# ScalarE copies y, the last inputs of a chunk are placed in two halves, the carry is moved amid the softplus, and queue order and head are rearranged

### What is the reference?

```python
def _forward(x, ln_w, ln_b, w_xproj, w_dt, b_dt, A_log, Dp, w_out):
    mu = jnp.mean(x, axis=-1, keepdims=True)
    var = jnp.var(x, axis=-1, keepdims=True)
    xn = (x - mu) / jnp.sqrt(var + EPS) * ln_w + ln_b
    proj = xn @ w_xproj
    dtr = proj[..., :DT_RANK]
    B_ssm = proj[..., DT_RANK:DT_RANK + N_STATE]
    C_ssm = proj[..., DT_RANK + N_STATE:]
    delta = jax.nn.softplus(dtr @ w_dt + b_dt)
    A = -jnp.exp(A_log)
    def step(h, inp):
        dt, bt, xt, ct = inp
        dA = jnp.exp(dt[..., None] * A)
        h = dA * h + (dt * xt)[..., None] * bt[:, None, :]
        return (h, jnp.einsum('bdn,bn->bd', h, ct))
    ...
    return (y + x * Dp) @ w_out
x = x + _forward(_layernorm(x), ...)      # 32 sequences of 512 tokens, 256 channels, 64 states
s = jnp.einsum('btd,dm->btm', _layernorm(x), Win) + bin_
h = jax.nn.relu(s[..., None] * W1 + b1)
g = jnp.einsum('btmh,mh->btm', h, W2) + b2
x = x + jnp.einsum('btm,md->btd', g, Wout) + bout
```

### What was edited?

ScalarE takes over the copy of the sums of y to SBUF, right after it has placed the inputs of its slot, and the transpose of y waits for the addition before it. The inputs of a chunk's last unit are placed by two instructions of 64 channels each, with a signal of its own for the second, which the scan of slot 4 (slot 12 for the second chunk) and TensorE's next input matmul wait for. On GpSimd the first half of the carry comes before the last two operations of the softplus. On the queue the load of delta's first half goes ahead of the store of the output, and that of the second half ahead of the write of B. In the head, only two weight loads are waited for at the start, the other two come at the end of the first steps; the first chunk's inputs are all made in slot 15 of step -1; and three small waits and loads change places. Lines without a change are cut.

```diff
@@ -69,7 +69,7 @@
     EPS = 1e-5
-    WEIGHT_LOADS = 4
+    WEIGHT_LOADS = 2
     LEAD, LAG = 3, 2
@@ -80,7 +80,7 @@
     DX_REST, DELTA_FIRST = 9, 8
-    FIRST_INPUTS = (4, 4, 5, 6, 8, 9, 11, 12)
+    FIRST_INPUTS = (15,) * 8
@@ -191,17 +191,18 @@
          setup_dve, setup_act, setup_done, a_split, a_written, a_loaded, ffn_setup, ffn_biased, diag_made,
-         ffn_ready) = (
+         ffn_ready, late_weights) = (
             sig(name, 0) for name in (
 ...
                 "c_zeroed", "setup_dve", "setup_act", "setup_done", "a_split", "a_written", "a_loaded", "ffn_setup",
-                "ffn_biased", "diag_made", "ffn_ready"))
+                "ffn_biased", "diag_made", "ffn_ready", "late_weights"))
 ...
         input_placed = sig("input_placed", 16)
+        rest_placed = sig("rest_placed", 2)
         first_placed = [sig(f"first_placed{p}", 0) for p in range(2)]
@@ -362,6 +363,9 @@
                .then_inc(softplus_steps.handle, 1)
+
+        def softplus_end(eng, st):
+
             eng.wait_ge(*st.of(softplus_steps, OLD, 4))
             eng.tensor_tensor(sp_t[:, :, :], sp_t[:, :, :], sp_c[:, :, :], ALU.add).then_inc(softplus_steps.handle, 1)
@@ -420,10 +424,8 @@
             sp.dma_start(per_row_sb[:, :], per_row).then_inc(per_row_loaded.handle, 16)
-            loads = [sp.dma_start(dst, src).then_inc(weights_loaded.handle, 16) for dst, src in (
-                (x_proj_sb[:, :], x_proj), (wdt_sb[:, :], dt_proj), (out_proj_sb[:, :], out_proj),
-                (bout_sb[:, :], bout.to_broadcast([P, D])))]
-            assert len(loads) == WEIGHT_LOADS
+            sp.dma_start(x_proj_sb[:, :], x_proj).then_inc(weights_loaded.handle, 16)
+            sp.dma_start(wdt_sb[:, :], dt_proj).then_inc(weights_loaded.handle, 16)
@@ -512,14 +514,15 @@
                 write_b(Step(-2))
+                next_x(Step(-2))
                 load_a()
-                next_x(Step(-2))
                 load_b(Step(-1), 0)
 ...
                 write_delta(Step(-2))
-                sp.wait_ge(rows_zeroed.handle, 2)
+                sp.wait_ge(rows_zeroed.handle, 1)
                 load_dx(Step(-1), 0)
                 sp.wait_ge(*Step(-1).of(delta_written, 1))
+                sp.wait_ge(rows_zeroed.handle, 2)
                 load_delta(Step(0), 0, 0)
@@ -529,6 +532,8 @@
                 write_b(Step(0))
+                sp.dma_start(out_proj_sb[:, :], out_proj).then_inc(late_weights.handle, 16)
+                sp.dma_start(bout_sb[:, :], bout.to_broadcast([P, D])).then_inc(late_weights.handle, 16)
@@ -544,18 +549,18 @@
                 load_dx(st, 1)
+                sp.wait_ge(*st.of(delta_written, 1))
+                load_delta(Step(r + 1), 0, 0)
                 if is_tile(r - 2):
 ...
                     sp.dma_start(out[(r - 2) * P:(r - 1) * P, :], y_out[:, :]).then_inc(out_stored.handle, 16)
-                sp.wait_ge(*st.of(delta_written, 1))
-                load_delta(Step(r + 1), 0, 0)
                 if is_tile(r + 2):
 ...
                     write_delta(st)
+                load_delta(Step(r + 1), 0, 1)
                 if is_tile(r + LEAD):
                     write_b(Step(r + 1))
-                load_delta(Step(r + 1), 0, 1)
@@ -574,7 +579,7 @@
                 if last_chunk(st, k) and s == 1:
-                    pe.wait_ge(*st.of(input_placed, 0, UNITS))
+                    pe.wait_ge(*st.of(rest_placed, 0, 1))
                 if st.r == 0 and k == 0 and s == 0:
@@ -596,6 +601,8 @@
                     pe.wait_ge(*st.of(input_placed, 0, 8 * k + s))
+                    if s == 0:
+                        pe.wait_ge(*st.of(rest_placed, 0, k))
                 if s == 0:
@@ -622,6 +629,7 @@
                 pe.wait_ge(*st.of(y_copied, 0, k - 1))
+                pe.wait_ge(*st.of(z_made, -1, k))
                 if k == 0:
@@ -648,6 +656,8 @@
                     pe.wait_ge(a_loaded.handle, 16 * G)
+                if r == 1:
+                    pe.wait_ge(late_weights.handle, 16 * WEIGHT_LOADS)
                 if r == LAG:
@@ -768,10 +778,13 @@
                     act.wait_ge(*st.of(carried, 0, 2 * k + 2))
-                act.activation(state[:, (k + 1) % 2, :, 1 + 2 * G * s:1 + 2 * G * (s + 1)],
-                               filled[:, :].rearrange("p (t d) -> p d t", t=2 * G),
-                               ACT.Copy)\
-                   .then_inc(first_placed[0].handle if first_chunk(st, k) else input_placed.handle, 1)
+                placed = first_placed[0] if first_chunk(st, k) else input_placed
+                parts = 2 if s == UNITS - 1 else 1
+                for part in range(parts):
+                    ch = slice(part * (P // parts), (part + 1) * (P // parts))
+                    act.activation(state[:, (k + 1) % 2, ch, 1 + 2 * G * s:1 + 2 * G * (s + 1)],
+                                   filled[:, :].rearrange("p (t d) -> p d t", t=2 * G)[:, ch, :],
+                                   ACT.Copy).then_inc((rest_placed if part else placed).handle, 1)
@@ -817,10 +830,21 @@
                                .then_inc(r_made.handle, 1)
+                        for c in range(2):
+                            if slot == y_slot(st, c, 0) and is_chunk(2 * r + c - 2):
+                                copy_y(st, c)
                         if s == PLACE_C:
 ...
+
+            def copy_y(st, k):
+
+                act.wait_ge(*st.of(y_summed, 0, k - 1))
+                act.wait_ge(*st.of(y_turned, 0, k - 2))
+                sums = y_ps if 2 * st.r + k - 2 < CHUNKS - 1 else input_ps
+                act.activation(y_tok[:, :].rearrange("p (g q) -> p g q", g=G),
+                               sums[:, 0:P].rearrange("p (q g) -> p g q", g=G), ACT.Copy).then_inc(y_copied.handle, 1)
@@ -952,9 +976,6 @@
                     for s in range(UNITS):
-                        for c in range(2):
-                            if UNITS * k + s == y_slot(st, c, 0) and is_chunk(2 * r + c - 2):
-                                copy_y(st, c)
                         if is_chunk(2 * r + k):
@@ -963,6 +984,8 @@
                                 dve.wait_ge(*st.of(input_placed, 0, 8 * k))
+                            if s == UNITS // 2:
+                                dve.wait_ge(*st.of(rest_placed, 0, k))
                             if s % 4 == 0:
@@ -973,17 +996,9 @@
                         run_finish(finish, st, UNITS * k + s)
-                if r == -1:
+                if r == -2:
 ...
-
-            def copy_y(st, k):
-
-                dve.wait_ge(*st.of(y_summed, 0, k - 1))
-                dve.wait_ge(*st.of(y_turned, 0, k - 2))
-                sums = y_ps if 2 * st.r + k - 2 < CHUNKS - 1 else input_ps
-                dve.tensor_copy(y_tok[:, :].rearrange("p (g q) -> p g q", g=G),
-                                sums[:, 0:P].rearrange("p (q g) -> p g q", g=G)).then_inc(y_copied.handle, 1)
@@ -1015,6 +1030,7 @@
                         softplus_sum(dve, st)
+                        softplus_end(dve, st)
                 if is_tile(r + OLD) and slot == (dx_slot(st) + 1 if first_of_all(st) else DX_REST):
@@ -1160,9 +1176,13 @@
                 carry(st, 0, 0)
+                if old and r >= 0:
+                    softplus_end(pool, st)
                 carry(st, 0, 1)
 ...
                     rest_of_delta(pool, st)
+                if r == LAG:
+                    pool.wait_ge(late_weights.handle, 16 * WEIGHT_LOADS)
                 if is_tile(r - 2):
```

### What does the profiler show before the change?

The page is one execution under the profiler, slowest core; times in us unless marked ns, Lnnn a source line. Parts: engine busy times, 40 slices in busy tenths (PEclk is TensorE's granted clock), DMA queues, the critical chain, the costliest instruction groups (busy, mean ns, idle before and its releaser), DMA issues.

```text
span 790.8 us, 16970 instructions; the slowest of 8 cores (786.5 to 790.8 us)
## 1 busy us (share of the span) xinstructions
PE 662.9 (84%) x6560; PEld 346.0 (44%) x6560; DVE 697.4 (88%) x587; ACT 657.2 (83%) x990; POOL 541.2 (68%) x334
## 2 busy tenths in 40 slices
PE   2267989898899989899898988989898989899895
PEld 2222444444444545344453544444444444444363
DVE  6449999989999998989899899999989999999991
ACT  3258989798989989798998989898898989798933
POOL 7619578795959789594968969595966959521310
PEclk9996999999999999999999999999999999999996
DMA  3332121222222222222221222221222122221000
GB/s 85 79 90 77 44 59 56 62 66 57 75 53 70 62 54 67 51 80 47 71 61 55 64 58 73 52 75 50 62 67 57 58 56 72 50 68 37 24 15 14
DMA packets 72145, 46.94 MB, mean 59 GB/s; under 512 B 56057, under 2 KB 62650, under 8 KB 71994
## 3 DMA queue, kind: packets, MB, share of 16 engines
q1 hardware_dynamic: 72066, 45.87, 21.1%
HBM read 34.11 MB, written 11.73 MB: 58 GB/s over the span
## 4 chain that ended last, share of the span: by engine, by line
POOL 45%; issue 18%; PE 15%; ACT 9%; DVE 6%; SPq 4%; DMA 3%; ACTq 0%; POOLq 0%; DVEq 0%
PE y_ps L642 6%; DVE state L969 5%; POOL sp_c L352 4%; POOL sp_c L363 4%; POOL sp_t L366 4%; POOL sp_c L361 4%; POOL rstd L1144 3%; POOL delta_parts_sb L380 3%; POOL sp_c L354 3%; POOL dx_parts_sb L388 3%; POOL x L1170 3%; POOL sp_t L375 3%; POOL root_diag L1148 3%; ACT decay L784 3%; PE input_ps L603 3%
## 5 line engine op out<-in xcount | busy, mean ns | idle before, releaser
L969 DVE TENSOR_TENSOR_SCAN state<-decay,state 128x1040 f32<-128x1040 f32 x256 | 612.7, 2426 | 30.8 <-POOL state L1111 17.0
L771 ACT ACTIVATE state<-input_ps 128x1024 f32<-128x1024 f32 x248 | 276.9, 1117 | 60.6 <-PE input_ps L603 57.1
L642 PE MATMUL y_ps<-state,c_cols 128*32 128x128 f32 x3968 | 281.2, 411 | 31.0 <-DVE y_tok L985 27.8
L784 ACT ACTIVATE decay<-exponent_ps 128x1024 f32<-128x1024 f32 x252 | 261.9, 1039 | 7.3 <-PE exponent_ps L584 6.4
L584 PE MATMUL exponent_ps<-delta_rows,a_rows 128*128 128x256 bf16 x1008 | 158.8, 282 | 41.7 <-ACT decay L784 28.8
L642 PEld LDWEIGHTS y_ps<-state,c_cols 128*32 128x32 f32 x3968 | 124.9, 120 | 117.2 <-issue 86.1
L603 PE MATMUL input_ps<-dx_rows,b_rows 128*128 128x512 bf16 x504 | 160.3, 401 | 0.3 <-ACT state L771 0.2
L584 PEld LDWEIGHTS exponent_ps<-delta_rows,a_rows 128*128 128x128 bf16 x1008 | 89.3, 101 | 117.4 <-ACT decay L784 84.7
L1111 POOL COPY state<-state 128x64 f32<-128x64 f32 x56 | 19.9, 372 | 135.5 <-DVE state L969 135.5
L603 PEld LDWEIGHTS input_ps<-dx_rows,b_rows 128*128 128x128 bf16 x504 | 29.3, 98 | 110.3 <-issue 84.6
L899 ACT ACTIVATE hidden<-post_ps,hidden_bias,per_row_sb 128x128 f32<-128x128 f32 x120 | 50.1, 494 | 1.3 <-PE post_ps L739 0.9
(11 more groups left out here) (131 smaller groups left out, 641.1 us busy)
## 6 DMA issues: line engine op xcount, KB each, us to landing
b_rows<-b_parts SPq DMA_DIRECT2D x128, 72.0 KB
dx_rows<-dx_parts SPq DMA_DIRECT2D x128, 72.0 KB
delta_rows<-delta_parts SPq DMA_DIRECT2D x256, 36.0 KB
b_parts<-b_parts_sb SPq DMA_DIRECT2D x64, 48.0 KB, 1.9
dx_parts<-dx_parts_sb SPq DMA_DIRECT2D x64, 48.0 KB, 2.0
delta_parts<-delta_parts_sb SPq DMA_DIRECT2D x32, 96.0 KB, 2.2
x_in<-in_x SPq DMA_DIRECT2D x16, 128.0 KB, 2.3
x_res<-in_x SPq DMA_DIRECT2D x16, 128.0 KB, 2.2
```

The lines of the kernel that those rows point to most:

```text
L642: last = mm(y_ps[32 * g:32 * g + 32, 0:P], c_cols[:, kp, t, :], state[:, kp, :, 1 + G * (2 * s + n) + g], start=(s == 0 and n == 0), stop= ...
L771: act.activation(state[:, (k + 1) % 2, :, 1 + 2 * G * s:1 + 2 * G * (s + 1)], filled[:, :].rearrange("p (t d) -> p d t", t=2 * G), ACT.Copy)\
L784: act.activation(decay[:, s % 4, :, 1:W], exponent_of(st, k, s)[:, :].rearrange("p (d t) -> p d t", t=TC), ACT.Exp).then_inc(decay_made.ha ...
L969: dve.tensor_tensor_scan(stretch, decay[:, s % 4, :, :].rearrange("p d t -> p (d t)"), stretch, 0.0, ALU.mult, ALU.add).then_inc(scanned.h ...
```

### What were the times without the change?

| what | value |
|---|---|
| time, median of 3 | 791.98 us |
| the profiled execution's own time; its span on the slowest core | 792.61 us; 790.8 us |
| VectorE busy | 697.4 us (88%), of it 612.7 in 256 scans of 2426 ns |
| TensorE busy | 662.9 us (84%) |
| ScalarE busy | 657.2 us (83%), of it 276.9 in 248 placements of 1117 ns |
| GpSimd busy | 541.2 us (68%) |
| idle just before the scans | 30.8 us, of it 17.0 released by the carry (line 1111) |
| granted TensorE clock, mean by core | 0.962 to 0.978 |

### What was expected?

It took VectorE to bound the steady stretch: 17 us of carry wait plus 9 us of copies gives 26, of which 19 stay; with 4 us from the head the sum is 23 us, so 769 us, range 759 to 781.

### What happened to the run time?

Slower: a run takes 1.3% more time than it did.

The changed kernel takes 802.12 us (median of 4 runs, 801.37 to 803.55), against 792.05 us before in the same comparison: ratio 1.0129, 95% interval 1.0112 to 1.0147. It is 10.1 us slower. Its profiled execution took 801.75 us, with a span of 799.9 us on the slowest core.

A forecast was written before the change was run, and what follows sets the result against it.

The forecast's parts named there:

- What bounds the kernel: Steady stretch: VectorE bounds the kernel, so taking away its 32 copies of 0.28 us frees about 9 us on its path.
- The wait of 17.0 us for the carry vanishes: Scans on VectorE: with GpSimd's carry 3.4 us earlier, the wait of 17.0 us in 11 tiles should vanish.
- The softplus ends a little later for the carry inside it: GpSimd: the softplus ends when it did, a little later for the carry now inside it; no size given.
- A quarter off for waits in slots 8 and 9: ScalarE's cast of delta and TensorE's transpose of dx wait there in order; of 26 us gain, 19 stay.
- The way to the other side: Chunk's boundary: ScalarE becomes the bound, decays come about 2 us a tile later, about 796 us; chance of slower 0.06.
- TensorE's wait of 27.8 us for the copy mostly shrinks: TensorE's wait in 17 places mostly shrinks as ScalarE copies during a scan, feeding exponents earlier and removing some scan stalls.
- The earlier loads of delta end TensorE's wait of 11.9 us for rows, worth nothing: Earlier loads remove most of TensorE's 11.9 us wait for rows, largely hidden behind VectorE already; counted as nothing.
- The head gives 4 us: Head: without two large weight loads the first transpose starts 3 to 4 us sooner; 4 us kept at the first scan.

### Why was the prediction wrong?

The prediction was 769 us, range 759 to 781; measured were 802.1 us.

- **What bounds the kernel.** It said VectorE, since its scans and small operations fill nearly the whole tile, so that taking the copies of y off it would give 9 us. That step failed. VectorE is the busiest engine, but the tile is paced by a loop through GpSimd: from the last scan of a tile through GpSimd's chain of reciprocal roots, normalisation and softplus to the carry (before) or to the last softplus product (after), on which the second chunk's scans hang. The 8.4 us of copies on VectorE show it: with the carry in its old place the kernel took 787.2 us without them and 786.7 us with them. With the carry moved, the copies on ScalarE, which were to run in idle time, even cost 5.0 us (802.1 against 797.1).
- **The wait of 17.0 us for the carry vanishes.** It did (2.9 us are left), and this was not a gain. The carry was to come 3.4 us earlier, by the time of the two operations behind which it stood; it ended 1.5 us earlier in the tile (21.3 against 22.8 us after the tile's first scan, changed kernel against the same with the carry put back), because it took 2.3 us and not 0.3.
- **The softplus ends a little later for the carry inside it.** This is the term whose size decided, and it was given no number. By the durations in the profile before, 0.30 us for the carry and 0.73 for the product, it would be 0.3 us; but these were read from a place where VectorE stood idle because it waited for that very carry. With VectorE scanning, the carry takes 2.3 us and the product 2.6, and the product ends 1.9 us later in the tile (24.7 against 22.7 us after the last carry of the tile before).
- **A quarter off for waits in slots 8 and 9.** The place was right, the size was not: waits of the scans for `decay` rose from 9.2 to 26.0 us, and ScalarE's wait for the sum reached 17.2 us, TensorE's for the product 22.7 us. The way to the other side that it named, with 796 us, comes nearest to what happened: it had the softplus hold up ScalarE at the chunk's boundary. But it blamed ScalarE's copies and halves as much, of which the halves cost nothing (803.1 us without them), and not the carry; a slower kernel had a chance of 0.06.
- **TensorE's wait of 27.8 us for the copy mostly shrinks.** That failed: it only changed its releaser. The sums of y also wait for the last scan of their chunk, and TensorE now waits 35.7 us for that scan. The copy had come 0.28 us behind it.
- **The earlier loads of delta end TensorE's wait of 11.9 us for rows, worth nothing.** The wait is gone. What it was worth was not measured alone.
- **The head gives 4 us.** It gave 1.9. The first transpose started at 7.75 us instead of 9.79, because the next wait, for GpSimd's scaled diagonal, ended only then.

The main cause of the measured outcome is the carry's move ahead of the last two softplus operations. Alone in the kernel before it raised the time from 791.5 to 799.0 us; undone in the changed kernel it lowered it from 802.1 to 787.2. It puts a short operation of GpSimd, which ran in 0.3 us while VectorE was idle, beside a scan, and with it the product. In the middle tiles of the changed kernel (11 of 16, on all cores) a copy of 128x64 that began during a scan ended 0.1 us after that scan and took 2.3 us, and the product of 128x256 ended 0.5 us after it and took 2.62; halved to 128x128, the product ended 0.25 us after it and took 2.35. In turn, a scan that began while GpSimd's sum was running took 2.73 instead of 2.32 us. The Trainium skill, in SBUF — State Buffer, section Who interferes with whom, says that a VectorE instruction with two inputs in SBUF contends with a GpSimd instruction that reads SBUF, and calls the ports that they share an exclusive lock. The scan reads `decay` and `state` in SBUF, and the trace agrees: whichever came second was held up by the first.

So in the tiles at the full clock, set against the same kernel with the carry put back, the scan of slot 8 (the first of the second chunk) started 1.5 us earlier (21.45 against 22.93 us after the tile's first scan), but the product ended 2.1 us later (24.7 against 22.6), and the second chunk, which hangs on it, took 2.1 us longer (24.2 against 22.1). With half of the product left out of the changed kernel it ended 0.27 us earlier, and these tiles were 0.26 us shorter.

The 15.0 us between carry moved and carry put back split into two main parts. Tiles at the full clock take 45.67 instead of 45.03 us, 7 us over the 11 middle ones of the 16 tiles. Another 6.6 us are the clock: in the changed kernel 6 of 11 middle tiles take 46.8 us, because a stretch at 1.2 GHz begins 25 to 27 us into the tile, behind TensorE's wait for the product, where the decays are already late; that the wait itself brings the stretch there was not tried. The remaining 1.4 us lie outside the middle tiles. The copy of y on ScalarE adds 5.0 us only in company with the moved carry (802.1 against 797.1 us), through more of these tiles; what in the copy's move shifts them was not isolated. The rest of the change, head, queue order and two halves, is a gain: with carry and copy both put back the kernel took 786.7 us, 5.4 us less than before. Of this the head is 1.9 us and the stretch of the scans 2.9; in it the middle tiles take 45.15 instead of 45.37 us, and TensorE's waits for the rows of delta (11.9 us before) are gone. That the queue order gives this was not measured alone. The whole adds up as -5.4 for the rest, +10.4 for the carry's move beside it (786.7 to 797.1) and +5.0 for the copy: 10.0 of the measured 10.1 us.

### What carries over to other kernels?

A duration read while a neighbour stands idle holds only there: before an operation is moved out of a wait, price it by the same engine's operations beside the neighbour's work (here 2.0 to 2.9 us for nearly every one that began during a scan, whatever the size), and price what follows it anew. A wait of the busiest engine is not a loss by itself if another engine uses it to run its last operations fast; ask which loop sets the period, and test it by taking work from the engine that is thought to be the bound. An early result for one consumer is paid by the others in the queue behind it.

### What did the runs show of the hardware that was not expected?

- A GpSimd operation that begins during a scan ends a fixed time after that scan, so that its duration hardly depends on its size: halving the product from 256 to 128 columns took 2.62 us to 2.35 us (0.52 and 0.25 us after the scan, in all 88 middle tiles), and even the root of 128x1 took 2.63 us beside a scan (0.37 after it), in the run with the carry put back:

```profile
411.58 2.63 POOL L1153 TENSOR_TENSOR rstd<-rstd,minus_half 128x1 f32<-128x1 f32 x1
```

  In the kernel before, the same operation took 0.58 us in about a quarter of the tiles, when it began between two scans:

```profile
416.94 0.58 POOL L1137 TENSOR_TENSOR rstd<-rstd,minus_half 128x1 f32<-128x1 f32 x1
```

- It matters where in the tile a stretch of TensorE at 1.2 GHz falls more than how many there are: 7.1 a core with carry and copy put back, near the start of a tile, cost nothing (45.15 us with and without); 6.1 a core in the changed kernel, 25 to 27 us into it, cost 1.1 us each (46.75 against 45.67 us).
